# Layer 0's pair operands spread over partitions by DMA through DRAM

### Which function is being tuned?

```python
def layer0(x):                       # x: 4 samples x 96 channels x 32 x 32
    p = avgpool3x3(group_norm(x, 32))            # 'nlc'
    t = einsum('nlc,ocd->nlod', p, weight * mask)
    return x + einsum('nlod,nld->nlo', t, p) + bias   # y_o = sum over c,d of p_c p_d W[o,c,d]
x = layer0(x)
x = x + layer1(group_norm(x))        # in-projection, depthwise conv, four-way scan, c1, 3x3 depthwise c2, c3, squeeze
for l in (2, 3):                     # tokens: layer norm, linear attention (6 heads), layer norm, fp8 feed-forward
    x = x + attention_l(layer_norm(x)); x = x + feed_forward_l(layer_norm(x))
```

### Which lines change?

Selection and replica matmuls, the three-way bf16 split and the masks `k_use` go. The pooled channels are written to DRAM (twice, for cyclic reads); seven DMAs read back the replicas and 39 DMAs per sample each spread one group's second operand over 128 partitions, 512 KB, into a ring of six SBUF slots. DVE multiplies 1024 pixels at once, both operands from SBUF; PE only does the weight matmuls. The pair weights come first and in three pieces, sample 0's layer 0 no longer waits for the other weights, whose preparation on DVE is put after its thirteenth pair product. The loop over samples is unrolled, semaphores of layers 2 and 3 are shared, and fewer steps of layer 0 are laid beside the parts of layer 1. Layers 2 and 3 use ring slots as scratch.

```diff
-NP = 2 * NPAIR
-NSEL = 29
-REPLICA = [[0, 0, 0, 0], [1, 1, 1, 1], [2, 2, 2, 2], [0, 1, 0, 1]]
+NRING = 6
+NPC = 3
+PCOLS = NPAIR * C // NPC
...
-BESIDE = {"in": 2, "conv": 3.2, "proj": 0.5, "dt": 0.85, "chunk": 1, "ln": 2, "c1": 2, "c2": 2.2, "se": 1}
-BEFORE_PAIRS = 16
-SETUP = 16 * (len([n for n, _, _ in WEIGHTS if not n.startswith("pair")]) + len(CONSTS))
-def hybrid_kernel(nc, x_dram, out_dram, w, k):
+OWN = {"act_a": 1, "act_b": 11, "act_c": 16, "dve_a": 8, "dve_b": 53, "dve_c": 34}
+PREPARE = 12
+BESIDE = {"in": 2, "conv": 3.2, "proj": 0.5, "dt": 0.85, "chunk": 1, "ln": 1, "c1": 1, "c2": 1.2, "se": 1}
...
+            sp.dma_start(KC["k_grp"][:, :], k["k_grp"][:, :]).then_inc(ev["setup_g"], 16)
+            for i in range(NPC):
+                for dst, name in ((wsym, "pair_w"), (V, "pair_m"), (Y, "pair_wt"), (TMP, "pair_mt")):
+                    sp.dma_start(pair_part(dst, i), pair_part(w[name], i)).then_inc(ev[f"pair_dma{i}"], 16)
...
+            def spread(s):
+                sp.wait_ge(ev["pooled"], s + 1)
+                for j in range(3):
+                    for again in range(2):
+                        sp.dma_start(pool_dram[j, again * Q:(again + 1) * Q, :], pooled[j * Q:(j + 1) * Q, :]) \
+                            .then_inc(ev["pool_out"], 16)
+                sp.wait_ge(ev["pool_out"], (s + 1) * 6 * 16)
+                if s:
+                    sp.wait_ge(ev["l0_out"], s * 2)
+                for j in range(3):
+                    src = pool_dram[j:j + 1, 0:Q, :].broadcast_to([4, Q, L])
+                    sp.dma_start(row(rep, j), src).then_inc(ev["rep_in"], 16)
+                for q in range(4):
+                    sp.dma_start(row(rep, 3)[Q * q:Q * q + Q, :], pool_dram[q % 2, 0:Q, :]).then_inc(ev["rep_in"], 16)
+                for n in range(NPAIR):
+                    m = s * NPAIR + n
+                    if m >= NRING:
+                        sp.wait_ge(ev["pair_mm"], m - NRING + 1)
+                    if n < 8:
+                        src = pool_dram[1, 4 * n:4 * n + 4, :].rearrange("q (a l) -> q a l", a=1).broadcast_to([4, Q, L])
+                    elif n < 24:
+                        t = n - 8
+                        src = pool_dram[2, 2 * t:2 * t + 2, :].rearrange("q (a l) -> q a l", a=1).broadcast_to([2, 2 * Q, L])
+                    else:
+                        j, t = (n - 24) // 5, (n - 24) % 5
+                        src = bass.AP(tensor=pool_dram.tensor, offset=(j * 2 * Q + 4 * t) * L, ap=[[L, 4], [L, Q], [1, L]])
+                    sp.dma_start(slot(m), src).then_inc(ev[f"ring{m % NRING}"], 16)
+            spread(0)
             move(1)
-            with sp.Fori(0, NB - 2) as r:
-                move(r + 2)
-                store(r)
-            for s in range(NB - 2, NB):
+            for s in range(NB):
+                if s + 1 < NB:
+                    spread(s + 1)
+                if s + 2 < NB:
+                    move(s + 2)
                 store(s)
...
             def layer0(s):
                 yield from group_norm("g0", s)
-                for _ in range(6):
+                for _ in range(6 + 2):
                     yield "layer0"
-                pe.wait_ge(ev["pooled"], s + 1)
-                for j in range(4):
-                    if j >= 2:
-                        pe.wait_ge(ev["rep_sb"], s * 4 + j - 1)
-                    for h in range(2):
-                        last = mm(rep_ps[j % 2][:, h * HL:(h + 1) * HL], KC["k_rep"][:, j * 128:(j + 1) * 128],
-                                  pooled[:, h * HL:(h + 1) * HL], start=True, stop=True)
-                    last.then_inc(ev["rep_mm"], 1)
+                for t in range(NPAIR):
+                    n = s * NPAIR + t
+                    if s == 0 and t % (NPAIR // NPC) == 0:
+                        pe.wait_ge(ev["wsym"], t // (NPAIR // NPC) + 1)
+                    pe.wait_ge(ev["pair_pp"], n + 1)
+                    for h, cs in halves:
+                        last = mm(px[0:C, cs], wsym[:, t * C:(t + 1) * C], slot(n)[:, cs],
+                                  start=(t == 0), stop=(t == NPAIR - 1), skip_group_check=True)
+                    last.then_inc(ev["pair_mm"], 1)
                     yield "layer0"
-                    yield "layer0"
-                def broadcast(n):
-                    h, t = n // NPAIR, n % NPAIR
-                    _, _, blk, sel = PAIRS[t]
-                    mm(bc_ps[n % 3], KC["k_sel"][:, sel * 128:(sel + 1) * 128],
-                       split[:, blk * L + h * HL:blk * L + (h + 1) * HL], start=True, stop=True).then_inc(ev["pair_bc"], 1)
-                pe.wait_ge(ev["rep_sb"], s * 4 + 4)
-                pe.wait_ge(ev["rep_split"], s * 3 + 3)
-                broadcast(0)
-                broadcast(1)
                 yield "layer0"
-                for n in range(NP + 2):
-                    if 1 <= n <= NP:
-                        pe.wait_ge(ev["pair_pp"], s * NP + n)
-                    if n + 2 < NP:
-                        broadcast(n + 2)
-                    if 1 <= n <= NP:
-                        if n == NPAIR + 1:
-                            pe.wait_ge(ev["l0_out"], s * 2 + 1)
-                        t = (n - 1) % NPAIR
-                        mm(px[0:C, 0:HL], wsym[:, t * C:(t + 1) * C], pp[:, ((n - 1) % 2) * HL:((n - 1) % 2 + 1) * HL],
-                           start=(t == 0), stop=(t == NPAIR - 1)).then_inc(ev["pair_mm"], 1)
-                    yield "layer0"
...
-            first = layer0(0)
-            for _ in range(BEFORE_PAIRS):
-                next(first)
-            pe.wait_ge(ev["setup"], 2)
-            run(first)
-            sample(0, 1, None)
-            with pe.Fori(0, NB - 2) as r:
-                sample(r + 1, r + 2, r)
-            sample(NB - 1, None, NB - 2)
+            pe.wait_ge(ev["setup_g"], 16)
+            run(layer0(0))
+            pe.wait_ge(ev["setup_w"], SETUP)
+            pe.wait_ge(ev["setup"], 1)
+            for s in range(NB):
+                sample(s, s + 1 if s + 1 < NB else None, s - 1 if s else None)
...
-                for j in range(3):
-                    dve.wait_ge(ev["rep_hi"], s * 3 + j + 1)
-                    r, sp = pp[0:C, 0:L], split[:, j * L:(j + 1) * L]
-                    own_a(v.tensor_tensor(r, row(rep, j, C), sp, sub), s)
-                    own_a(v.tensor_copy(sp[Q:2 * Q, :], r[Q:2 * Q, :]), s)
-                    yield "layer0"
-                    own_a(v.tensor_copy(sp[2 * Q:C, :], r[2 * Q:C, :]), s)
-                    v.tensor_tensor(sp[2 * Q:C, :], r[2 * Q:C, :], sp[2 * Q:C, :], sub).then_inc(ev["rep_split"], 1)
-                    dve.wait_ge(ev["rep_split"], s * 3 + j + 1)
-                    yield "layer0"
+                if s == 0:
+                    for i in range(NPC):
+                        symmetric(i)
                 yield "layer0"
                 yield "layer0"
+                dve.wait_ge(ev["rep_in"], (s + 1) * 7 * 16)
+                for t in range(NPAIR):
+                    n = s * NPAIR + t
+                    dve.wait_ge(ev[f"ring{n % NRING}"], (n // NRING + 1) * 16)
+                    v.tensor_tensor(slot(n), row(rep, PAIRS[t][1]), slot(n), mul).then_inc(ev["pair_pp"], 1)
+                    if s == 0 and t == PREPARE:
+                        prepare()
+                    yield "layer0"
+                dve.wait_ge(ev["pair_mm"], (s + 1) * NPAIR)
+                for h, cs in halves:
+                    v.scalar_tensor_tensor(x0[:, cs], px[0:C, cs], col("bias0", 0, C), x0[:, cs], add, add) \
+                        .then_inc(ev["l0_out"], 1)
                 yield "layer0"
-                dve.wait_ge(ev["rep_sb"], s * 4 + 4)
-                for n in range(NP + 2):
-                    if n in (NPAIR + 1, NP + 1):
-                        h = (n - 2) // NPAIR
-                        dve.wait_ge(ev["pair_mm"], s * NP + (h + 1) * NPAIR)
-                        cs = slice(h * HL, (h + 1) * HL)
-                        v.scalar_tensor_tensor(x0[:, cs], px[0:C, 0:HL], col("bias0", 0, C), x0[:, cs], add, add) \
-                            .then_inc(ev["l0_out"], 1)
-                    if n < NP:
-                        dve.wait_ge(ev["pair_bc"], s * NP + n + 1)
-                        if n >= 2:
-                            dve.wait_ge(ev["pair_mm"], s * NP + n - 1)
-                        h, t = n // NPAIR, n % NPAIR
-                        a = PAIRS[t][1]
-                        v.tensor_tensor(pp[:, (n % 2) * HL:(n % 2 + 1) * HL], rep[:, a * L + h * HL:a * L + (h + 1) * HL],
-                                        bc_ps[n % 3], mul).then_inc(ev["pair_pp"], 1)
-                    yield "layer0"
...
+            def prepare():
+                dve.wait_ge(ev["setup_w"], SETUP)
+                o = own.k0
+                o(v.memset(dcol(D_EPS), LN_EPS))
...
+            def symmetric(i):
+                dve.wait_ge(ev[f"pair_dma{i}"], 64)
```

(181 more changed lines are left out.)

198 lines of the change are left out of this document (78 added, 120 removed).

### What does the profiler show before the change?

How to read it: one execution, slowest core, us unless ns; L and a number is a source line. 1 busy time by engine, 2 the same in 40 slices (tenths; PEclk the granted TensorE clock), 3 DMA queues, 4 the chain that set the end, 5 groups by cost and what they waited for, 6 DMA issues and landing times.

```text
span 1742.3 us, 12162 instructions
## 1 busy us (share of the span) xinstructions
PE 1220.4 (70%) x4044; PEld 524.3 (30%) x4044; DVE 966.5 (55%) x1187; ACT 584.3 (34%) x664; POOL 396.4 (23%) x178
## 2 busy tenths in 40 slices
PE   0299363968787585978887585978888485965365
PEld 0033112722233131732232131732233131731122
DVE  3866437265665658265564758366564849243044
ACT  0100363221413564221423554221323554222433
POOL 0300342000721522000540522000540522002600
PEclk9889655979897555978998655988998655985566
DMA  8000000000000000000000000000000000000000
GB/s 287 0 0 1 9 0 1 1 1 1 0 1 9 0 0 1 10 1 1 0 1 11 0 0 0 10 1 1 0 1 1 0 0 0 10 1 0 0 0 9
DMA packets 4964, 16.14 MB, mean 9 GB/s; under 512 B 1408, under 2 KB 3168, under 8 KB 4288
## 3 DMA queue, kind: packets, MB, share of 16 engines
q1 hardware_dynamic: 4896, 15.27, 2.7%
HBM read 13.70 MB, written 1.57 MB: 9 GB/s over the span
## 4 chain that ended last, share of the span: by engine, by line
PE 46%; DVE 23%; issue 19%; ACT 5%; POOL 4%; DMA 1%; SPq 1%; DVEq 0%; POOLq 0%; ACTq 0%
PE px L381 9%; DVE TMP L1016 4%; PE pc L480 3%; PE pc L485 3%; DVE pp L1004 2%; PE pc L362 2%; PE pb L453 2%; PE pc L336 2%; POOL TMP L1317 2%; DVE pp L950 2%; PE pa L447 1%; PE pc L482 1%; PE pc L487 1%; PE pa L538 1%; DMA TMP<-pair_mt_dram 1%
## 5 line engine op out<-in xcount | busy, mean ns | idle before, releaser
L1317 POOL TENSOR_TENSOR TMP<-TMP 128x1024 f32<-128x1024 f32 x96 | 248.2, 2586 | 614.6 <-ACT TMP L692 608.7
L381 PE MATMUL px<-pp,wsym 128*96 128x512 f32 x624 | 339.4, 627 | 16.5 <-DVE x L995 10.9
L1004 DVE TENSOR_TENSOR pp<-rep,pc 128x512 f32<-128x512 f32 x208 | 141.8, 686 | 127.7 <-PE px L381 123.2
L692 ACT ACTIVATE TMP<-TMP,cols 128x1024 f32<-128x1024 f32 x108 | 122.0, 1145 | 87.9 <-POOL TMP L1317 87.8
L381 PEld LDWEIGHTS px<-pp,wsym 128*96 128x96 f32 x624 | 107.0, 173 | 80.7 <-issue 36.3
L1016 DVE SCALAR_TENSOR_TENSOR TMP<-TMP,cols 128x1024 f32<-128x1024 f32 x64 | 123.8, 1934 | 0.7
L362 PE MATMUL pc<-split,k_sel 96*128 96x512 bf16 x208 | 84.6, 411 | 46.9 <-DVE pp L1004 46.9
L1004 DVE TENSOR_TENSOR pp<-rep,px 128x512 f32<-128x512 f32 x104 | 71.4, 687 | 78.0 <-PE px L381 64.2
L1356 POOL TENSOR_TENSOR V<-V,Y 128x1024 f32<-128x1024 f32 x24 | 57.2, 2383 | 168.9 <-DVE Y L1058 168.9
L771 ACT ACTIVATE Y<-pc 128x768 f32<-128x768 f32 x32 | 26.0, 811 | 164.0 <-PE pc L487 148.7
L592 PE MATMUL pc<-split,w1q 96*128 96x512 fp8e5 x32 | 16.2, 609 | 88.4 <-DVE split L952 85.6
(11 more groups left out here) (258 smaller groups left out, 2245.3 us busy)
## 6 DMA issues: line engine op xcount, KB each, us to landing
wsym<-pair_w_dram SPq DMA_DIRECT2D x1, 1872.0 KB, 12.4
V<-pair_m_dram SPq DMA_DIRECT2D x1, 1872.0 KB, 16.4
Y<-pair_wt_dram SPq DMA_DIRECT2D x1, 1872.0 KB, 19.0
TMP<-pair_mt_dram SPq DMA_DIRECT2D x1, 1872.0 KB, 22.8
x<-x_dram SPq DMA_DIRECT2D x4, 384.0 KB, 3.3
out_dram<-xb SPq DMA_DIRECT2D x4, 384.0 KB, 3.0
rep<-k_sel_dram SPq DMA_DIRECT2D x1, 1392.0 KB, 8.9
w_c<-w_c_dram SPq DMA_DIRECT2D x1, 384.0 KB, 4.3
```

The costliest lines, as they stand in the source:

```text
L381: mm(px[0:C, 0:HL], wsym[:, t * C:(t + 1) * C], pp[:, ((n - 1) % 2) * HL:((n - 1) % 2 + 1) * HL], start=(t == 0), stop=(t == NPAIR - 1)).t ...
L692: fn(img(acc if t == 0 else prod[n % 2]), tap(pads, i, t), ACT.Copy, scale=col(*w)).then_inc(ev[done], 1)
L1004: v.tensor_tensor(pp[:, (n % 2) * HL:(n % 2 + 1) * HL], rep[:, a * L + h * HL:a * L + (h + 1) * HL], bc_ps[n % 3], mul).then_inc(ev["pair_ ...
L1317: g.tensor_tensor(acc, acc, prod[n % 2], ALU.add).then_inc(ev[added], 1)
```

### How long did it take before?

| What | us |
|---|---|
| time, median of 3 runs (1742.12 to 1742.46) | 1742.36 |
| span of the profiled execution | 1742.3 |
| busy: PE, DVE, ACT, POOL | 1220.4, 966.5, 584.3, 396.4 |
| DVE first operation, after the setup loads | 22.26 |
| pooled channels of sample 0 start to be written | 58.82 |
| first pair product of sample 0 | 90.9 |
| in-projection of sample 0 | 185.67 |
| POOL's c2 taps in sample 0 | 447.17 to 490.34 |

### What was expected?

Sample 0's pairs were put at 67 us on PE and 68 us of DMA; in samples 1 to 3, DVE and GpSimd alternate. 1742 - 68 (sample 0) - 30 (samples 1 to 3) = 1644 us, 8 in 10 between 1600 and 1695.

### Did it help?

Run time went up by 33.4%.

The kernel with the change takes 2323.12 us (median of 4 runs, 2320.32 to 2331.72) against 1742.24 us before: a ratio of 1.334, 95% interval 1.332 to 1.337. The profiled execution spans 2318.6 us. The time lies 581 us above the kernel before and far outside the range of the prediction.

The account below looks back on a forecast made before the run.

Parts of the forecast that it names:

- the price of the ring transfers: Layer 0's pairs in sample 0: each moves 512 KB, 1.75 us at 299 GB/s, 68 us if that rate holds.
- The strongest way to slower: 4 KB rows broadcast from DRAM at a third of the setup's rate, about 5 us a pair, about 1950 us; slower 0.06.
- The early start of sample 0: Sample 0's layer 0 starts when x lands: first product near 44 us, end near 118 instead of 186, 68 us saved.
- The price of the selection matmul: On PE in layer 0: 1.235 us a half pair less 0.86 for the pair matmul's passes leaves 0.375 us.
- The shared samples: Samples 1 to 3, layer 0 beside layer 1: 78 us instead of about 85, 10 us saved per sample, 30 in all.

### Why was the prediction wrong?

**The main cause.** The forecast was 1644 us, faster; the kernel takes 2323 us. The step that failed is the price of the ring transfers: "each pair moves 512 KB, 1.75 us at 299 GB/s, 68 us if that rate holds". That rate had been read from setup loads of whole tiles, with 96 or 128 partitions outermost. The outermost size is the count in the first pair of a transfer's access pattern; the ring transfers have 4 or 2 there, and they ran on 4 or 2 of 16 DMA engines. The mean busy share of the 16 engines (the DMA share) was 0.23 and 0.13, and 512 KB took 5.08 and 10.17 us in place of 1.75. Per sample that is 23 x 5.08 + 16 x 10.17 = 279.6 us of transfers, where 68 us were forecast. In the second sample the products run from 551.06 to 827.41 us, and the next in-projection follows at 847.33: the period is 496.5 us where it was 358.6.

With only the order of the dimensions changed in ring and replica transfers, to 32 or 64 outermost, the same bytes from the same rows gave 1612.2 us. With each slot and replica split into DMAs of 32 partitions, in the old layout, it was 1637.1 us. Reading distinct rows with 4 and 2 outermost left 2325.3 us.

The Trainium skill states a rule for the number of engines on its page "DMA: Bandwidth & Descriptors", in the sections "Why a DMA increments its semaphore by 16 and not by 1" and "Rules for kernel authors": it is the largest number up to 16 that divides the slowest dimension above size one on both sides; for a DMA issued from SyncE, as here, the lowest-numbered engines are taken, and an outermost dimension of size c below 16 "confines the whole DMA to at most c engines". The shares of 0.23 and 0.13 agree with it, and so do the 2795 us when transfers with 4 outermost were split into two with 2 outermost; which engines were taken, no record here shows.

**The strongest way to slower.** It was named as DRAM rows coming at a third of the setup's rate, 5 us a pair, 1950 us, with a chance of 0.06. Its 5 us came near for 23 of 39 groups by luck: its mechanism (4 KB rows broadcast from DRAM are slow) was wrong. With 32 or 64 outermost the same rows came in the same pieces at 286 GB/s. The other 16 groups took twice as long, so each sample lost 135 to 165 us and not 80.

**The early start of sample 0.** Forecast: first product at 44 us, 67 us of pairs, layer 0 done at 118 us instead of 186, so 68 us saved. In the kernel as changed the first product came at 63.73 us. With 32 or 64 outermost it came at 49.09 us and the in-projection, with which layer 1 starts, at 134.44 us instead of 185.67: 51.2 us saved. The direction holds, the size does not. Five of the missing microseconds are the later first product. Nine are the pair matmuls, which took from 50.46 to 126.85 us, 76.4 us and not 67; for 4.65 us of that TensorE (PE) stood still while VectorE (DVE) prepared the other weights.

The price of the selection matmul was misread as well. The forecast divided all records of a 100 us stretch by three and got 1.235 us a half pair; but the pairs ended at about 178 us, inside that stretch. The timeline of DVE before shows the true step, 1.08 us:

```profile
170.75 0.69 DVE L1004 TENSOR_TENSOR pp<-rep,pc 128x512 f32<-128x512 f32 x1 [0.39 <-PE px L381]
171.83 0.69 DVE L1004 TENSOR_TENSOR pp<-rep,px 128x512 f32<-128x512 f32 x1 [0.39 <-PE px L381]
172.90 0.69 DVE L1004 TENSOR_TENSOR pp<-rep,pc 128x512 f32<-128x512 f32 x1 [0.39 <-PE px L381]
```

With 0.86 us for the pair matmul's two passes, the selection matmul cost PE 0.22 us a half pair and not 0.375. At that price 17 us a sample went with it, not 29.

**The shared samples.** Forecast: 10 us saved in each of three, all of it in the stage in which DVE and GpSimd (POOL) add up the taps of the depthwise convolution c2; there the two were to take turns, 16 x (2.35 + 1.22) = 57 us (56 as written). With 32 or 64 outermost the periods between in-projections are 330.1, 368.8 and 368.2 us against 358.6, 397.2 and 392.7: 28.4, 28.4 and 24.5 us saved. That the engines take turns was right. Here is DVE in that stage of this kernel, then GpSimd:

```profile
383.61 3.37 DVE L987 SCALAR_TENSOR_TENSOR TMP<-TMP,cols 128x1024 f32<-128x1024 f32 x1
387.01 6.53 DVE L969 TENSOR_TENSOR ring<-rep,ring 128x1024 f32<-128x1024 f32 x2
393.47 3.36 DVE L987 SCALAR_TENSOR_TENSOR TMP<-TMP,cols 128x1024 f32<-128x1024 f32 x1
```

```profile
379.37 22.95 POOL L1284 TENSOR_TENSOR TMP<-TMP 128x1024 f32<-128x1024 f32 x7
```

A DVE operation with both inputs in SBUF takes 3.3 us there instead of 1.22, and GpSimd's 7 take 22.95 us, 3.28 us each; all 16 take 51.7 us where they took 43.2. The Trainium skill says on its page "SBUF — State Buffer", in the section "SBUF: two separate sides", that the port pair that VectorE and GpSimd share is held for a whole instruction. The trace agrees to 0.3 us: 2.35 + 1.22 would be 3.57 us a turn.

What was mis-sized is how much is gained, and where. The forecast placed 25 products in this stage, 78 us from GpSimd's start to the last pair; 18 products were found there, 11 of them beside GpSimd, and 69.8 us where it was 84.5. That is 14.7 us saved. Another 19.1 us came ahead of the stage, between in-projection and GpSimd's start (242.4 us against 261.5), where the forecast had put nothing, and 5.3 us were lost behind it. These figures are of the first period.

**What this makes of the number.** With the ring's transfers cured, the kernel's 1612 us lies near the forecast of 1644 us, but in part by luck: sample 0 saved 17 us less than forecast, the other three together 51 us more.

### What carries over to other kernels?

A DMA rate read from one transfer may be carried to another only after comparing the outermost sizes. Multiply the DMA share of a stretch by 16: here a share of 0.25 or 0.13 beside a waiting consumer meant the time of 4 or 2 engines, not a slow memory. When a row is to be spread over partitions, put the long dimension (the partitions, or the copies) outermost and the 2 or 4 rows inside, by choosing the partition order of everything that is computed with it; this gave 1612 us. Where the layout is fixed, several DMAs with 32 outermost do it, at about 0.52 us an issue; this gave 1637 us. Splitting into transfers with a smaller outermost size made it worse (2795 us), and six slots under way at once did not raise the share above 4/16 and 2/16.

### What did the runs show of the hardware?

- Two DMAs of 256 KB with 2 outermost, issued one after the other on one queue, together used the time of two engines (share 0.13) and took 10.17 us for 512 KB, where one DMA with 4 outermost takes 5.08 us. Splitting a transfer made it slower by two.
- Transfers of one queue do overlap where engines are free: in the kernel with the change, DMAs with 32 outermost, issued behind three with 4 outermost, lifted the share to 0.73 (42 to 43 us) while the first three, 1.5 MB at 5.08 us per 512 KB, were still under way.
- A full DMA share does not mean a full rate: with four DMAs of 32 partitions a slot it was 1.00 at 220 GB/s (50 to 130 us), with one DMA of 128 partitions 0.81 at 288 GB/s (97 to 122 us).
- Many engines reading the same few 4 KB DRAM rows at once do not hinder each other visibly: 286 GB/s between 50 and 75 us with 32 or 64 outermost, against 299 GB/s (before) and 342 GB/s (after) for the setup tiles.
- TensorE's granted clock followed its idleness. In the slow stretch of the change, where it idled between pairs, the mean granted clock was 0.60 (180 to 250 us), between the levels of 1.2 and 2.4 GHz; with 32 or 64 outermost it was 1.00 (50 to 75 us). PE's busy time rose to 1276.3 us for less work than before (1220.4 us), and fell to 1104.4 us with 32 or 64 outermost.
